# One of the eight comparisons of each one-hot, made on ScalarE (ACT) instead of VectorE (DVE) while the tables are loaded

## The chip, the cores and the metric

The kernel runs on one core of a Trainium2 chip. The metric is the device time in microseconds (us) of one execution. The engines are TensorE (PE; PEld is its weight load), VectorE (DVE), ScalarE (ACT), GpSimd (POOL) and SyncE (SP).

## The reference

```python
e = stack([tbl_f[ids[:, f]] for f in range(26)], axis=1)      # 2048 x 26 x 128, float32
sd = einsum('bfd,bd->bf', e, dense)
ss = einsum('bfd,bgd->bfg', e, e)
z = concatenate([dense, sd, upper triangle of ss (325 pairs), dense], axis=1)
h = maximum(z @ W_top1 + b_top1, 0)                            # 512
h = maximum(h @ W_top2 + b_top2, 0)                            # 256
y = h @ W_top3                                                 # 2048 x 1
```

For each of 2048 samples 26 rows of 128 numbers are looked up in 26 tables, every pair of rows and every row with the dense features is multiplied, and a small network of three layers follows.

## The kernel before

**Two ways of looking up.** Sixteen tables are read by GpSimd: line 396 is an indirect DMA that brings one row for each of 128 samples. There are 8 groups of 256 samples, two tiles of 128 in each, and 16 tables, so 256 such gathers, one after the other in GpSimd's queue. They go into a ring of three tiles of `E`. The other ten tables have 1000 rows each and are kept in SBUF. A row of such a table is picked by a matrix product with a one-hot: partition p holds the rows 8p to 8p+7, and the chunk c of the one-hot is 1 where the sample's id equals 8p+c. Each chunk is one comparison of 128x256 on DVE (line 701, function `make_onehot`), eight a table and group. TensorE then makes 16 products a table and group (line 414, `pick`), since each table is held as two float32r parts, `table_hi` and `table_lo`.

**The loading phase.** In its first 45 us or so the kernel brings the ten tables through a ring of three raw buffers. For table n: SP's queue loads the raw table (a load waits for the `table_lo` of table n-3) and the ids as a row broadcast to all partitions (a ring of six). ACT makes `table_hi` (line 666). DVE makes the eight comparisons and then `table_lo` = raw - `table_hi` (line 783). PE waits for both and picks (a ring of three one-hots). Between tables ACT also copies out what was picked (`copy_picked`, line 581) and PE's transposes of the gathered rows (`copy_rows`, line 572), issues the loads of the first layer's weights after table 4, and splits them after table 8. All five engines go through their lists strictly in order.

**The groups.** In group g PE transposes the gathered rows (line 433), multiplies the pairs (line 451), runs the three layers, and picks for group g+1 in between. The transposes of the second tile of group g stand at its start and those of the first tile of group g+1 in its middle. A run of transposes (four tables, the last run one) waits for the gathers of its tables. The products of pairs go to HBM and come back as `zT` in another order before layer 1 (line 474).

## Time and profile before

| | |
|---|---|
| median of 3 runs | 364.74 us (363.92 to 365.83) |
| the profiled execution | 363.74 us, of which the span of instructions is 361.9 us |
| PE busy | 323.1 us, 89% of the span |
| POOL busy | 247.7 us, 68% |
| DVE busy | 262.3 us, 72% |
| ACT busy | 146.1 us, 40% |

A share of busy time is a mean over the whole span. Here the loading phase (0 to 45 us) has DVE at 94 to 100% from 10 to 40 us and PE at 59 to 80%, and the groups from 60 us to 335 us have PE at 99 to 100%. What an engine waited for stands in brackets behind a row of the timeline.

### The profile page before, as it was taken

The numbers are of one execution on the slowest core, as the hardware profiler recorded it, in microseconds if no ns is written. First come the engines' busy times: TensorE is split into PE (matmuls) and PEld (weight loads), VectorE is DVE, ScalarE is ACT, GpSimd is POOL, SyncE is SP. The second block draws the span as 40 slices with busy tenths as digits, with TensorE's granted clock in tenths as the row PEclk, the third lists the DMA queues.
The fourth block names the chain that finished last, engine by engine and source line by source line (L and its number), as shares of the span: only waits on it lengthen the run. The fifth ranks groups of instructions, "written<-read, shape, count | busy, mean of one in ns | idle before, by whom it ended". The sixth has DMA issues, their size and how long they took to land.

```text
span 361.9 us, 10309 instructions
## 1 busy us (share of the span) xinstructions
PE 323.1 (89%) x4194; PEld 309.8 (86%) x4194; DVE 262.3 (72%) x745; ACT 146.1 (40%) x246; POOL 247.7 (68%) x260
## 2 busy tenths in 40 slices
PE   0776589999999999999999999999999999999255
PEld 0675479999999989999999999998999899997254
DVE  4999997978769577967698777967796868832012
ACT  2364554253525253435415452435343441536103
POOL 5777777777777777777777777777777777772000
PEclk9999999999999999999999999999999999999859
DMA  5999696573365436483459736454656345320310
GB/s 164 246 277 364 160 118 161 141 123 95 78 172 109 129 85 169 121 112 94 114 155 98 121 80 170 123 122 82 161 126 113 92 95 156 80 57 24 100 27 0
DMA packets 41559, 45.36 MB, mean 125 GB/s; under 512 B 21664, under 2 KB 34600, under 8 KB 41512
## 3 DMA queue, kind: packets, MB, share of 16 engines
q1 hardware_dynamic: 28021, 22.92, 30.7%
q0 software_dynamic: 8192, 16.79, 17.6%
q10 hardware_dynamic: 5299, 4.98, 4.7%
q8 instruction: 33, 0.54, 0.6%
q14 instruction: 14, 0.11, 0.1%
HBM read 38.47 MB, written 6.20 MB: 123 GB/s over the span
## 4 chain that ended last, share of the span: by engine, by line
POOL 63%; issue 21%; PE 9%; DMA 3%; ACT 1%; SPq 1%; DVE 1%; ACTq 0%; POOLq 0%
POOL E L396 63%; PE bank_H L474 2%; PE bank_E L414 2%; PE bank_G L451 2%; DMA squares<-shared 1%; SPq L287 1%; DMA E<-in_tbl,idx 1%; PE bank_H L480 1%; DMA idx<-in_idx 1%; DMA zT<-squares 1%; PE bank_H L496 0%; PE bank_T L433 0%; PE bank_G L496 0%; ACT h1T_hi L633 0%; PE bank_T L522 0%
## 5 line engine op out<-in xcount | busy, mean ns | idle before, releaser
L396 POOL DMA_INDIRECT E<-in_tbl,idx x256 | 247.5, 967 | 80.5 <-issue 77.9
L701 DVE TENSOR_SCALAR onehot<-rows,vid 128x256 fp32r<-128x256 int32 x640 | 200.0, 386 | 22.9 <-PE bank_E L414 18.6
L414 PE MATMUL bank_E<-onehot,table_hi 128*128 128x256 f32 x640 | 160.0, 289 | 20.9 <-DVE table_lo L783 20.9
L414 PE MATMUL bank_E<-onehot,table_lo 128*128 128x256 f32 x640 | 156.9, 284 | 0.0
L414 PEld LDWEIGHTS bank_E<-onehot,table_hi 128*128 128x128 f32 x640 | 123.6, 193 | 23.4 <-DVE table_lo L783 22.7
L414 PEld LDWEIGHTS bank_E<-onehot,table_lo 128*128 128x128 f32 x640 | 123.9, 194 | 0.0
L581 ACT ACTIVATE ET<-bank_E 128x512 f32<-128x512 f32 x40 | 32.8, 820 | 95.3 <-PE bank_E L414 92.3
L451 PEld LDWEIGHTS bank_G<-ET 128*54 128x54 f32 x2048 | 53.8, 130 | 7.3 <-issue 5.2
L451 PE MATMUL bank_G<-ET 128*54 128x54 f32 x2048 | 57.0, 214 | 1.3 <-DVE ET L708 0.9
L594 ACT ACTIVATE shared<-bank_G 119x432 f32<-119x432 f32 x64 | 34.0, 532 | 33.3 <-PE bank_G L451 28.8
L737 DVE TENSOR_TENSOR h1T_lo<-shared,h1T_hi 128x512 fp32r<-128x512 f32 x16 | 11.1, 693 | 33.4 <-ACT h1T_hi L633 33.4
L474 PE MATMUL bank_H<-zT_hi,w1p_hi 128*128 128x256 f32 (+1 forms) x96 | 24.7, 295 | 10.4 <-ACT zT_hi L621 10.4
L474 PEld LDWEIGHTS bank_H<-zT_hi,w1p_hi 128*128 128x128 f32 (+1 forms) x96 | 19.5, 203 | 10.6 <-ACT zT_hi L621 10.6
L474 PE MATMUL bank_H<-zT_hi,w1p_lo 128*128 128x256 f32 (+1 forms) x96 | 24.5, 292 | 0.0
L433 PE MATMUL bank_T<-ident,E 128*128 128x128 f32 x128 | 20.1, 280 | 0.3 <-DMA E<-in_tbl,idx 0.3
L474 PEld LDWEIGHTS bank_H<-zT_hi,w1p_lo 128*128 128x128 f32 (+1 forms) x96 | 19.5, 203 | 0.0
L572 ACT ACTIVATE ET<-bank_T 128x512 f32<-128x512 f32 (+1 forms) x32 | 18.8, 621 | 0.4
L708 DVE COPY ET<-bank_T 128x512 f32<-128x512 f32 x8 | 5.5, 692 | 18.4 <-PE bank_T L433 18.4
L731 DVE TENSOR_TENSOR zT_lo<-zT,zT_hi 128x768 fp32r<-128x768 f32 x8 | 7.7, 968 | 14.8 <-ACT zT_hi L621 14.8
L628 ACT ACTIVATE shared<-bank_H,b_sb 128x256 f32<-128x256 f32 x16 | 6.7, 471 | 24.6 <-PE bank_H L480 24.6
L666 ACT ACTIVATE table_hi<-shared 128x1024 fp32r<-128x1024 f32 x10 | 10.5, 1054 | 13.9 <-DMA shared<-in_tbl 13.9
L433 PEld LDWEIGHTS bank_T<-ident,E 128*128 128x128 f32 x128 | 14.2, 140 | 1.5 <-DMA E<-in_tbl,idx 0.6
(61 smaller groups left out, 293.8 us busy)
## 6 DMA issues: line engine op xcount, KB each, us to landing
rows<-in_rows SPq DMA_DIRECT2D x80, 128.0 KB, 5.8
shared<-in_tbl SPq DMA_DIRECT2D x10, 512.0 KB, 7.2
E<-in_tbl,idx POOLq DMA_INDIRECT x256
squares<-shared ACTq DMA_DIRECT2D x16, 189.0 KB
squares<-shared SPq DMA_DIRECT2D x16, 189.0 KB
zT<-squares SPq DMA_DIRECT2D x62, 26.0 KB
dense<-in_dense SPq DMA_DIRECT2D x8, 128.0 KB
E<-in_w1p ACTq DMA_DIRECT2D x1, 768.0 KB, 8.7
```

The source lines that it names most:

```text
L396: pool.indirect_dma_start(out=E[:, tile % ETILES, table, :], out_offset=None, in_=gathered_tables[table], in_offset=bass.IndirectOffsetOnA ...
L414: last = nc.tensor.matmul(bank[bank_of(("PICK", g, unit))][:, half * GROUP:(half + 1) * GROUP], part[:, k, c * D:(c + 1) * D], onehot[:, n ...
L433: last = nc.tensor.transpose(bank[b][:, k * P:(k + 1) * P], src, ident[:, :])
L451: last = nc.tensor.matmul(bank[b][r0:r0 + PROWS, k * PROWS:(k + 1) * PROWS], pair, pair, start=True, stop=True, tile_position=(0, r0))
L474: nc.tensor.matmul(l1_out(m), w[0:n, c, m * P:(m + 1) * P], zT_hi[0:n, c, :], start=False, stop=False)
L572: nc.scalar.activation(et_slots(u), t_rows(g, u), ACT.Copy).then_inc(bank_empty[bank_of(("T", g, u))], 1)
L581: nc.scalar.activation(ET[:, :, :, s:s + n], bank[b][:, 0:n * GROUP].rearrange("d (f j p) -> d p j f", f=n, j=NJ), ACT.Copy).then_inc(bank ...
L594: nc.scalar.activation(G[:, :, UNIT_P * u:UNIT_P * (u + 1)], bank[b][0:ROWS, 0:UNIT_P * PROWS].rearrange("m (k c) -> m c k", k=UNIT_P), AC ...
L666: nc.scalar.activation(table_hi[:, n, :], raw[:, n % STAGE, :], ACT.Copy).then_inc(hi_ready, 1)
L701: last = nc.vector.tensor_scalar(onehot[:, n % RING, c, :], rows_sb[n % ROWRING][:, :], vid[:, c:c + 1], None, op0=ALU.is_equal)
L731: nc.vector.tensor_tensor(zT_lo[:, :, :], zT[:, :, :], zT_hi[:, :, :].bitcast(F32), op=ALU.subtract).then_inc(z_lo_ready, 1)
L737: nc.vector.tensor_tensor(h1T_lo[:, half, :], h1T[:, half, :], h1T_hi[:, half, :].bitcast(F32), op=ALU.subtract).then_inc(h1_lo_ready, 1)
```

## The change

In the loading phase only (the one-hots of group 0), DVE makes seven comparisons a table, and ACT makes the eighth chunk in two instructions: the absolute value of (id - row number) into a part of `zT` that is not yet used, then the larger of 0 and (1 - that distance), which is 1 where they are equal and 0 elsewhere. `vid` gets two more columns for it. ACT waits for its own first instruction before the second (`distance_ready`), PE waits for ACT's part too (`onehot_act_ready`), and SP's loads of ids wait for ACT having read the old ones.

```diff
@@ sync, load_rows
                     sync.wait_ge(onehot_ready, n - ROWRING + 1)
+                    if n - ROWRING < NX:
+                        sync.wait_ge(distance_ready, n - ROWRING + 1)
@@ tensor, pick
                 pe.wait_ge(onehot_ready, n + 1)
+                if g == 0:
+                    pe.wait_ge(onehot_act_ready, k + 1)
@@ scalar
+            def last_onehot(k):
+                act.wait_ge(rows_loaded[k % ROWRING], 16 * (k // ROWRING + 1))
+                if k >= RING:
+                    act.wait_ge(onehot_used, k - RING + 1)
+                if k >= 2:
+                    act.wait_ge(onehot_act_ready, k - 1)
+
+                nc.scalar.activation(zT[:, k % 2, :], rows_sb[k % ROWRING][:, :], ACT.Abs, bias=vid[:, VC:VC + 1]
+                                     ).then_inc(distance_ready, 1)
+                act.wait_ge(distance_ready, k + 1)
+                nc.scalar.activation(onehot[:, k % RING, ACT_CHUNK, :], zT[:, k % 2, :], ACT.Relu,
+                                     bias=vid[:, VC + 1:VC + 2], scale=-1.0).then_inc(onehot_act_ready, 1)
+
+            act.wait_ge(consts_loaded, 16 * 2)
             for n in range(NX):
                 act.wait_ge(raw_loaded[n % STAGE], 16 * (n // STAGE + 1))
                 nc.scalar.activation(table_hi[:, n, :], raw[:, n % STAGE, :], ACT.Copy).then_inc(hi_ready, 1)
+                last_onehot(n)
@@ vector, make_onehot
-                for c in range(VC):
+                for c in range(VC if g else ACT_CHUNK):
```

ACT's list around the tables 7 to 9, before: `table_hi` is the split of a table, `w1p_hi` that of the first layer's weights.

```order
L666 ACTIVATE table_hi<-shared 128x1024 [waits raw_loaded1]
L666 ACTIVATE table_hi<-shared 128x1024 [waits raw_loaded2]
L673 ACTIVATE w1p_hi<-E 128x1536 [waits w1a_loaded]
L581 ACTIVATE ET<-bank_E 128x256x2 [waits onehot_used]
L666 ACTIVATE table_hi<-shared 128x1024 [waits raw_loaded0]
```

The same piece of ACT's list with the change:

```order
L688 ACTIVATE table_hi<-shared 128x1024 [waits raw_loaded1]
L679 ACTIVATE zT<-rows,vid 128x256 [waits onehot_act_ready,onehot_used,rows_loaded1]
L682 ACTIVATE onehot<-zT,vid 128x256 [waits distance_ready]
L688 ACTIVATE table_hi<-shared 128x1024 [waits raw_loaded2]
L679 ACTIVATE zT<-rows,vid 128x256 [waits onehot_act_ready,onehot_used,rows_loaded2]
L682 ACTIVATE onehot<-zT,vid 128x256 [waits distance_ready]
L696 ACTIVATE w1p_hi<-E 128x1536 [waits w1a_loaded]
L589 ACTIVATE ET<-bank_E 128x256x2 [waits onehot_used]
L688 ACTIVATE table_hi<-shared 128x1024 [waits raw_loaded0]
```

Two instructions follow each `table_hi` and stand ahead of everything that ACT did next, the `table_hi` of the next table among it. The only load of ACT's function table in the list stays the one ahead of the first `table_hi`.

DVE's list for the tables 0 and 1, before:

```order
L701 TENSOR_SCALAR onehot<-rows,vid 128x256 [waits rows_loaded0,consts_loaded]
L701 TENSOR_SCALAR onehot<-rows,vid 128x256 x7
L783 TENSOR_TENSOR table_lo<-shared,table_hi 128x1024 [waits hi_ready]
L701 TENSOR_SCALAR onehot<-rows,vid 128x256 [waits rows_loaded1]
L701 TENSOR_SCALAR onehot<-rows,vid 128x256 x7
```

And with the change:

```order
L724 TENSOR_SCALAR onehot<-rows,vid 128x256 [waits rows_loaded0,consts_loaded]
L724 TENSOR_SCALAR onehot<-rows,vid 128x256 x6
L806 TENSOR_TENSOR table_lo<-shared,table_hi 128x1024 [waits hi_ready]
L724 TENSOR_SCALAR onehot<-rows,vid 128x256 [waits rows_loaded1]
L724 TENSOR_SCALAR onehot<-rows,vid 128x256 x6
```

One comparison a table is gone from DVE; nothing is moved past anything else there. GpSimd's list does not change.

## Rows read from the trace of the kernel before

**Rows 1.** Page: chain that ended last; costliest group.

```profile
POOL 63%; issue 21%; PE 9%; DMA 3%; ACT 1%; SPq 1%; DVE 1%; ACTq 0%; POOLq 0%
L396 POOL DMA_INDIRECT E<-in_tbl,idx x256 | 247.5, 967 | 80.5 <-issue 77.9
```

**Rows 2.** Timeline, GpSimd: start, duration, line, op, count, idle before it.

```profile
3.04 1.08 POOL L396 DMA_INDIRECT E<-in_tbl,idx  x1 [2.60 <-DMA idx<-in_idx]
...
16.94 1.45 POOL L396 DMA_INDIRECT E<-in_tbl,idx  x1 [0.30 <-issue]
...
21.20 1.44 POOL L396 DMA_INDIRECT E<-in_tbl,idx  x1 [0.31 <-issue]
...
40.46 1.42 POOL L396 DMA_INDIRECT E<-in_tbl,idx  x1 [0.30 <-issue]
...
43.44 0.94 POOL L396 DMA_INDIRECT E<-in_tbl,idx  x1 [0.30 <-issue]
44.68 1.96 POOL L396 DMA_INDIRECT E<-in_tbl,idx  x1 [0.30 <-issue]
46.95 0.95 POOL L396 DMA_INDIRECT E<-in_tbl,idx  x1 [0.30 <-issue]
...
327.43 0.95 POOL L396 DMA_INDIRECT E<-in_tbl,idx  x1 [0.30 <-issue]
```

**Rows 3.** Timeline, TensorE's weight loads at the transposes.

```profile
54.43 0.14 PEld L433 LDWEIGHTS bank_H<-ident,E 128*128 128x128 f32 x1 [1.83 <-DMA E<-in_tbl,idx]
...
71.00 0.14 PEld L433 LDWEIGHTS bank_T<-ident,dense 128*128 128x128 f32 x1
...
307.52 0.14 PEld L433 LDWEIGHTS bank_T<-ident,dense 128*128 128x128 f32 x1
...
309.01 0.42 PEld L433 LDWEIGHTS bank_G<-ident,E 128*128 128x128 f32 x4 [0.15 <-DMA E<-in_tbl,idx]
309.99 0.14 PEld L433 LDWEIGHTS bank_T<-ident,E 128*128 128x128 f32 x1 [0.56 <-DMA E<-in_tbl,idx]
```

**Rows 4.** Chain that ended last: start, duration, what.

```profile
307.38 2.52 DMA E<-in_tbl,idx
...
314.16 2.82 PE bank_H L474 x24
...
347.56 4.90 PE bank_H L474 x24
```

**Rows 5.** Timeline, VectorE, loading phase.

```profile
5.74 2.50 DVE L701 TENSOR_SCALAR onehot<-rows,vid 128x256 fp32r<-128x256 int32 x8 [3.90 <-DMA ident<-in_ident]
...
16.34 1.23 DVE L783 TENSOR_TENSOR table_lo<-shared,table_hi 128x1024 fp32r<-128x1024 f32 x1 [0.59 <-ACT table_hi L666]
...
20.57 1.23 DVE L783 TENSOR_TENSOR table_lo<-shared,table_hi 128x1024 fp32r<-128x1024 f32 x1 [0.57 <-ACT table_hi L666]
...
35.47 1.24 DVE L783 TENSOR_TENSOR table_lo<-shared,table_hi 128x1024 fp32r<-128x1024 f32 x1
...
43.42 1.26 DVE L783 TENSOR_TENSOR table_lo<-shared,table_hi 128x1024 fp32r<-128x1024 f32 x1
```

**Rows 6.** Timeline, ScalarE, loading phase.

```profile
15.25 1.06 ACT L666 ACTIVATE table_hi<-shared 128x1024 fp32r<-128x1024 f32 x1 [4.19 <-DMA shared<-in_tbl]
...
34.38 1.06 ACT L666 ACTIVATE table_hi<-shared 128x1024 fp32r<-128x1024 f32 x1 [1.86 <-DMA shared<-in_tbl]
```

**Rows 7.** Page: ScalarE on 128x256 with a bias column.

```profile
L628 ACT ACTIVATE shared<-bank_H,b_sb 128x256 f32<-128x256 f32 x16 | 6.7, 471 | 24.6 <-PE bank_H L480 24.6
```

**Rows 8.** One line's instructions (608): duration ns min/median/max.

```profile
L608 ACT ACTIVATE xT_hi<-ET x8: 642/674/696, 55.0 to 331.5; 128x256 fp32r<-128x256 f32 x8
```

**Rows 9.** Windows: busy time of each engine, clock, DMA share, GB/s.

```profile
20.00:30.00 10.00, 6.87 (x53) 5.95 (x52) 9.43 (x23) 6.18 (x9) 7.85 (x8) 1.00 0.94 305
30.00:40.00 10.00, 5.89 (x45) 5.25 (x44) 10.00 (x25) 5.91 (x8) 7.56 (x9) 1.00 0.89 296
```

**Rows 10.** Timeline, TensorE: the last table's first product.

```profile
44.74 0.39 PE L414 MATMUL bank_E<-onehot,table_hi 128*128 128x256 f32 x1 [2.05 <-DVE table_lo L783]
```

More of the change, by code:

```diff
@@ L83 @@
 WRITES = NJ
+ACT_CHUNK = VC - 1
 H1, H2 = 512, 256
@@ L177, in build @@
         ident = sb("ident", [P, P])
-        vid = sb("vid", [P, VC])
+        vid = sb("vid", [P, VC + 2])
         w1p_hi = sb("w1p_hi", [P, len(CHUNK), H1], F32R)
@@ L230, in build @@
         onehot_ready = sem("onehot_ready")
+        onehot_act_ready = sem("onehot_act_ready")
+        distance_ready = sem("distance_ready")
         onehot_used = sem("onehot_used")
@@ L821 @@
     vid = (VC * np.arange(P)[:, None] + np.arange(VC)[None, :]).astype(np.float32)
+    vid = np.concatenate([vid, -vid[:, ACT_CHUNK:ACT_CHUNK + 1], np.ones((P, 1), np.float32)], axis=1)
     host = {
```

## The prediction

> **What bounds the kernel.** I read the chain that ended last first, because the shares of busy time mislead here: PE is busiest with 89% and POOL has 68%. The chain is POOL for 63% and "issue" for 21% [rows 1]. The issue part is the 0.30 us between one gather and the next, so both are one thing: GpSimd putting out 256 gathers. Their group shows 247.5 us busy and 80.5 us idle, of which 77.9 is "issue", and the other 2.60 is the wait for the first ids at 3.04 [rows 1, 2]. GpSimd never waits for a buffer, for PE or for DVE. It runs from 3.04 to 328.4 us whatever the others do.
>
> Next I read who waits for the gathers. PE's transposes show three such waits after the tables are loaded: 1.83 us at 54.43, for the last gather of the second tile, then 0.15 at 309.01 and 0.56 at 309.99, for the last gathers of the first tile of group 7 [rows 3]. Between them PE runs without one, but it closes in on GpSimd. PE takes (307.52 - 71.00)/6 = 39.4 us a group [rows 3], and GpSimd, from 46.95 to 327.43 in 222 steps, 1.263 us a gather or 40.4 us a group of 32 [rows 2]. PE starts the groups behind GpSimd and catches up with it at group 7. There the chain passes over: the gather of 307.38 lands 2.52 us later, and PE goes on at 309.99 [rows 3, 4]. From there to the end PE's list and the tail set the time.
>
> So there are two gates between the loading phase and the end. At 54.43 anything that PE has won so far is added to a wait of 1.83 us. At 309.99 anything that it has won since is added to a wait of 0.56 us, or 0.71 with the 0.15 before it.
>
> **The change, part by part.** (a) DVE. A table's eight comparisons take 2.50 us [rows 5], so one takes about 0.32, and ten tables save 3.2 us of DVE time. This does not become 3.2 us of an earlier finish even in the loading phase. DVE's `table_lo` waits for ACT's `table_hi` at tables 2 and 3, for 0.59 and 0.57 us [rows 5], and `table_hi` of table 2 waited 4.19 us for the raw table from HBM [rows 6]. At table 7 it starts at 35.47, when `table_hi`, begun at 34.38 after a 1.86 us wait for its DMA, has just ended at 35.44 [rows 5, 6]: no wait is shown, and there is no slack either. The raw loads are held by the DMA engines, which are 94% and 89% busy from 20 to 40 us [rows 9]. A raw load is issued by the `table_lo` of three tables before, so it goes out earlier by what DVE has won by then, but a queue this full gives back only part of it. The savings of tables 0 to 2 are lost at table 2, that of table 3 is lost for the most part, and those of 4 to 7 (1.3 us) shrink at table 7 to between 0 and 0.4. Tables 8 and 9 keep theirs, 0.64. I expect the last `table_lo`, now at 43.42, and PE's last pick, now at 44.74 after 2.05 us of waiting for it [rows 5, 10], 0.6 to 1.0 us earlier; I take 0.7.
>
> (b) ACT. Twenty instructions of 128x256 are added. No row shows an absolute value of integers, nor ACT waiting for itself. The nearest row is 0.471 us for 128x256 with a bias column [rows 7]; above it stands 0.674 for a strided one [rows 8], below it a quarter of the 1.06 of a `table_hi` of 1024 columns [rows 6], 0.26. With 0.03 to 0.3 us for the wait in between, a table costs 0.55 to 1.65, and I take 1.0, the price of the nearest row. Does this fit? From 20 to 40 us ACT is busy 6.18 + 5.91 = 12.1 of 20 us [rows 9], with five tables in it: 12.1 + 5.0 = 17.1, at the upper end 20.3. It fits at my price and is just full at the upper end. Within a table, PE needs ACT's chunk when `table_lo` is ready. DVE takes 1.23 us for that after `table_hi`, and ACT about 1.0 for its chunk, so PE is not held. What is queued behind the two instructions is `copy_picked`, `copy_rows` and the next `table_hi`. The tightest place is after table 4, where ACT also copies two things: the next `table_hi` is 1 us later and about as late as DVE can use it. At table 8 the split of the layer-1 weights stands between, and I reckon `table_hi` of table 9 ready at 41.2 against a DVE that comes for it at 42.7. Cost on the path: 0 to 0.3, inside the 0.7.
>
> (c) The waits of SP for `distance_ready` and the two further columns of `vid`: the distance of table n is there about 1 us after `table_hi` of n, and SP asks for it six rows of ids later. Nothing, at either end.
>
> (d) At the gate of 54.43 the 0.7 us go into the wait, which becomes about 2.5. The gather that it waits for was issued at 43.44 [rows 2] and took some 11 us to land behind the loads of ids and tables. Its issue does not move. Those loads go out up to 0.7 us earlier, so it may land 0 to 0.7 earlier, or as much later if more of them stand in front. Either way the second gate takes it: less than 0.71 later shows nothing at the end, and earlier shows nothing either.
>
> Sum: 363.74 - 3.2 (DVE) + 2.5 (given back to DMA waits in the loading phase) + 0.7 (given back at 54.43) = 363.74 for an execution like the profiled one. That one was 1.00 us under the median, and I add nothing else: 364.7 us.
>
> **The Trainium skill.** All but four of the first 33 gathers take 0.94 to 1.08 us, and four take 1.45, 1.44, 1.42 and 1.96 us [rows 2], while DVE is busy all the time. The Trainium skill, SBUF — State Buffer, "Who interferes with whom", says that a `tensor_scalar` in its two-port mode locks the port pair that GpSimd needs, and GpSimd then blocks. By that rule every comparison taken off DVE frees the engine that bounds this kernel. The trace speaks against it for these comparisons: gathers lie under the 80 of them all along, and 29 do not stretch. It stays as a rival.
>
> **Rivals.** R1, the gates are not there: the whole DVE saving reaches the end, 364.74 - 3.2 = 361.5. For it speaks that PE waits for DVE at each table; against it the three waits for gathers, and that GpSimd's chain has no gap. 3%.
>
> R2, GpSimd is held up less. If the four long gathers fell to 0.95, GpSimd would be 0.50 + 0.49 + 0.47 + 1.01 = 2.5 us earlier at gate 2, and 1.5 us at gate 1, where three of them come before. PE would then leave gate 1 1.5 us earlier and gate 2 at most 1.5 + 0.7 = 2.2 earlier: 362.5. Against it: two of the four begin while DVE does a subtraction, which the change keeps. 5%.
>
> R3, the other side: ACT becomes what the loading phase waits for, because the absolute value of integers or the wait on itself is dear. With c us a table, 12.1 + 5c passes 20 us at c = 1.6. Over ten tables each further us of c costs 10 us, but the first 1.83 + 0.71 = 2.5 us of PE's delay vanish in the gates. At c = 2.1 PE is 5 us late, and the end is 5 - 2.5 = 2.5 later: 367.2. It decides from c = 1.85 on. For it speaks that ACT's slack after table 4 is used up; against it that even the dearest row of this size gives 1.65. 4%.
>
> R4, the tail. PE idles while the pairs go through HBM, and its clock falls to 1.2 GHz there: the 24 products of line 474 take 4.90 us in group 7, against 2.82 in group 6 [rows 4]. If that falls otherwise by chance or by the shift, the end moves by up to 2.1 us. The change does not alter the idle time, so this is spread and no effect: 6%, half in each direction, and only a third of it over 1.8 us.
>
> **Numbers.** The forecast, that nothing can be measured, has 82%, R1 3, R2 5, R3 4, R4 6. A difference under 0.5% (1.8 us) can't be told from none. Faster: R1 3, R2 4, R4 1 = 8%. Slower: R3 3, R4 1, and 2 for unseen trouble in the crowded DMA queues = 6%. Same: 86%. The range 363.2 to 366.0 takes the spread of the runs before, 363.92 to 365.83, and 0.7 below it for a gate that GpSimd passes a little earlier.
>
> **What would show it.** In the profile after: DVE's blocks of comparisons at about 2.2 us; its waits for `table_hi` at tables 2 and 3 longer, about 0.9, and a new one at table 7; ACT's pair at about 1.0 us a table; PE's last pick of the phase at 44.0; the wait at about 54.4 grown to some 2.5; PE released at about 310 by a gather; GpSimd's last gather at 327 to 328. I am wrong if PE's wait at 54 us is gone or its time moved by over 1 us with the end following, or if GpSimd's last gather starts over 1 us away from 327.4.

## The result: slower by 1.2%, and the profile after

The changed kernel takes 369.02 us (median of 4 runs, 368.13 to 373.46), the kernel before 364.33 us (4 runs, 363.62 to 365.83). The ratio is 1.0124, with a 95% interval of 1.0085 to 1.0162. The profiled execution took 368.63 us with a span of 366.7 us, against 363.74 and 361.9 before: 4.8 us more span. Medians here and below are of all executions, while ratios and intervals leave out the few that ran in the chip's slower state, into which any kernel can fall.

The page of the kernel after, its chain by engine and the group of the gathers (busy us, mean ns, idle before them):

```profile
POOL 55%; PE 20%; issue 19%; DMA 3%; ACT 1%; SPq 1%; DVE 1%; ACTq 0%; POOLq 0%
L402 POOL DMA_INDIRECT E<-in_tbl,idx x256 | 252.9, 988 | 80.2 <-issue 77.7
```

GpSimd's list is the same 256 gathers, and its idle time is still the 0.30 us before each. But the gathers now take 252.9 us in place of 247.5 [rows 1], and not because each is slower. Nearly all take the 0.94 or 0.95 us of before, and some take up to 1.83. GpSimd's timeline after the change (start, duration, line, idle before):

```profile
9.32 1.83 POOL L402 DMA_INDIRECT E<-in_tbl,idx  x1 [0.30 <-issue]
...
23.46 0.95 POOL L402 DMA_INDIRECT E<-in_tbl,idx  x1 [0.30 <-issue]
24.71 1.76 POOL L402 DMA_INDIRECT E<-in_tbl,idx  x1 [0.30 <-issue]
26.78 0.94 POOL L402 DMA_INDIRECT E<-in_tbl,idx  x1 [0.30 <-issue]
28.02 1.76 POOL L402 DMA_INDIRECT E<-in_tbl,idx  x1 [0.31 <-issue]
30.08 0.95 POOL L402 DMA_INDIRECT E<-in_tbl,idx  x1 [0.30 <-issue]
31.34 1.75 POOL L402 DMA_INDIRECT E<-in_tbl,idx  x1 [0.30 <-issue]
```

Every second gather is long here. Laid beside it, VectorE's timeline of the same stretch:

```profile
9.10 1.23 DVE L806 TENSOR_TENSOR table_lo<-shared,table_hi 128x1024 fp32r<-128x1024 f32 x1 [1.22 <-ACT table_hi L688]
...
21.11 1.22 DVE L806 TENSOR_TENSOR table_lo<-shared,table_hi 128x1024 fp32r<-128x1024 f32 x1 [1.99 <-ACT table_hi L688]
...
24.45 1.21 DVE L806 TENSOR_TENSOR table_lo<-shared,table_hi 128x1024 fp32r<-128x1024 f32 x1
25.57 2.26 DVE L724 TENSOR_SCALAR onehot<-rows,vid 128x256 fp32r<-128x256 int32 x7
27.76 1.21 DVE L806 TENSOR_TENSOR table_lo<-shared,table_hi 128x1024 fp32r<-128x1024 f32 x1
```

Each gather of 1.75 us or more starts 0.22 to 0.27 us after a subtraction `table_lo` has started, and ends 0.81 or 0.82 us after that subtraction ends: 9.10 + 1.23 = 10.33 and 9.32 + 1.83 = 11.15; 24.45 + 1.21 = 25.66 and 24.71 + 1.76 = 26.47. The gathers between two such, which start under comparisons, are not touched. Summed over the first 33 gathers, the time beyond 0.947 us each is 7.0 us after and 2.6 before. Over all 256 it is 10.5 and 5.1 (252.9 and 247.5 less 242.4). The last gather starts at 332.65 in place of 327.43 [rows 2].

Who waits for the gathers: TensorE's weight loads at the transposes, after.

```profile
55.81 0.71 PEld L441 LDWEIGHTS bank_T<-ident,E 128*128 128x128 f32 x4 [3.78 <-DMA E<-in_tbl,idx]
...
74.25 0.14 PEld L441 LDWEIGHTS bank_T<-ident,dense 128*128 128x128 f32 x1
...
233.74 0.42 PEld L441 LDWEIGHTS bank_G<-ident,E 128*128 128x128 f32 x4 [0.67 <-DMA E<-in_tbl,idx]
234.49 0.14 PEld L441 LDWEIGHTS bank_T<-ident,E 128*128 128x128 f32 x1 [0.32 <-DMA E<-in_tbl,idx]
...
275.81 0.14 PEld L441 LDWEIGHTS bank_T<-ident,E 128*128 128x128 f32 x1 [1.96 <-DMA E<-in_tbl,idx]
...
313.37 0.14 PEld L441 LDWEIGHTS bank_T<-ident,dense 128*128 128x128 f32 x1
```

The first gate grew from 1.83 to 3.78 us. GpSimd is late enough that PE catches up with it in groups 5 and 6 (233.74 to 275.81) and no longer in group 7. This gives a ledger against [rows 3]. At the first transposes of group 1, PE is 74.25 - 71.00 = 3.25 us later. In group 5 it waits 0.67 + 0.32, and in group 6 1.96, and its own pace from group to group gives back 0.35. So at 313.37 it is 5.85 later than at 307.52. The 0.71 us that it waited in group 7 before are gone, which leaves 5.1. The span ends 4.8 later, so the tail gives back 0.3.

Not all of the 3.25 us are the wait. The last transposes of the tile are 2.1 us later (56.51 in place of 54.43), and the other 1.2 us come behind them. There PE's granted clock is 0.50, its level of 1.2 GHz, for 3.3 us (the last three numbers of this row of the windows are clock, DMA share and GB/s), where it is 1.00 in the kernel before (54.43 to 57.00):

```profile
55.81:59.07 3.26, 3.26 (x15) 3.26 (x16) 2.10 (x7) 0.85 (x2) 2.35 (x4) 0.50 0.37 85
```

PE had made no product from 52.2 to 55.81. These 1.2 us do not reach the end: PE waits for GpSimd in groups 5 and 6, and would only have waited longer there.

The loading phase, as far as the forecast spoke of it: ACT's pair after a `table_hi`.

```profile
6.72 1.28 ACT L688 ACT_TABLE_LOAD   x1 [6.72 <-DMA shared<-in_tbl]
8.01 1.06 ACT L688 ACTIVATE table_hi<-shared 128x1024 fp32r<-128x1024 f32 x1
8.98 0.49 ACT L679 ACTIVATE zT<-rows,vid 128x256 f32<-128x256 int32 x1
9.50 0.51 ACT L682 ACTIVATE onehot<-zT,vid 128x256 fp32r<-128x256 f32 x1
```

The pair costs 9.50 + 0.51 - 8.98 = 1.03 us, and DVE's seven comparisons 2.26. The last table's first product starts at 44.62, in place of 44.74 [rows 10].

### The profile page after: what moved, and what is told of

It reads as the page before. It is cut to its first block, busy times and chain, and to the rows that moved or that the text cites. A ratio compares the mean times of both kernels' runs of the same rounds, so it can differ in the third digit from the quotient of the medians.

```text
span 366.7 us, 10344 instructions
## 1 busy us (share of the span) xinstructions
PE 325.9 (89%) x4194; PEld 312.5 (85%) x4194; DVE 258.9 (71%) x735; ACT 155.1 (42%) x266; POOL 253.1 (69%) x260
## 4 chain that ended last, share of the span: by engine, by line
POOL 55%; PE 20%; issue 19%; DMA 3%; ACT 1%; SPq 1%; DVE 1%; ACTq 0%; POOLq 0%
POOL E L402 55%; PE bank_E L422 7%; PE bank_G L459 4%; PE bank_H L482 3%; DMA squares<-shared 1%; DMA E<-in_tbl,idx 1%; PE bank_T L441 1%; PE bank_H L488 1%; SPq L291 1%; PE bank_H L504 1%; PE bank_G L504 1%; DMA idx<-in_idx 1%; PE bank_H L441 1%; DMA zT<-squares 0%; PE bank_H L473 0%
## 5 line engine op out<-in xcount | busy, mean ns | idle before, releaser
L402 POOL DMA_INDIRECT E<-in_tbl,idx x256 | 252.9, 988 | 80.2 <-issue 77.7
L724 DVE TENSOR_SCALAR onehot<-rows,vid 128x256 fp32r<-128x256 int32 x630 | 197.4, 387 | 24.3 <-PE bank_E L422 20.1
L422 PE MATMUL bank_E<-onehot,table_hi 128*128 128x256 f32 x640 | 161.9, 292 | 17.4 <-DVE table_lo L806 17.4
L422 PE MATMUL bank_E<-onehot,table_lo 128*128 128x256 f32 x640 | 158.8, 287 | 0.0
L422 PEld LDWEIGHTS bank_E<-onehot,table_hi 128*128 128x128 f32 x640 | 125.2, 196 | 19.5 <-DVE table_lo L806 19.0
L422 PEld LDWEIGHTS bank_E<-onehot,table_lo 128*128 128x128 f32 x640 | 125.3, 196 | 0.0
L482 PEld LDWEIGHTS bank_H<-zT_hi,w1p_hi 128*128 128x128 f32 (+1 forms) x96 | 19.2, 200 | 10.5 <-ACT zT_hi L629 10.5
L441 PE MATMUL bank_T<-ident,E 128*128 128x128 f32 x128 | 20.9, 286 | 7.8 <-DMA E<-in_tbl,idx 7.7
L806 DVE TENSOR_TENSOR table_lo<-shared,table_hi 128x1024 fp32r<-128x1024 f32 x10 | 12.1, 1212 | 5.0 <-ACT table_hi L688 5.0
```

The source lines that it names most:

```text
L402: pool.indirect_dma_start(out=E[:, tile % ETILES, table, :], out_offset=None, in_=gathered_tables[table], in_offset=bass.IndirectOffsetOnA ...
L422: last = nc.tensor.matmul(bank[bank_of(("PICK", g, unit))][:, half * GROUP:(half + 1) * GROUP], part[:, k, c * D:(c + 1) * D], onehot[:, n ...
L441: last = nc.tensor.transpose(bank[b][:, k * P:(k + 1) * P], src, ident[:, :])
L482: nc.tensor.matmul(l1_out(m), w[0:n, c, m * P:(m + 1) * P], zT_hi[0:n, c, :], start=False, stop=False)
L724: last = nc.vector.tensor_scalar(onehot[:, n % RING, c, :], rows_sb[n % ROWRING][:, :], vid[:, c:c + 1], None, op0=ALU.is_equal)
L806: nc.vector.tensor_tensor(table_lo[:, n, :], raw[:, n % STAGE, :], table_hi[:, n, :].bitcast(F32), op=ALU.subtract).then_inc(lo_ready, 1)
```

## The experiments

The expectations call the reading above P: a gather that starts while DVE is in a subtraction is held up to that one's end. The rivals were ACT's new work, DVE's lost comparison by itself, and later on the landing of the gathers. "Held time" below is what the gathers take beyond 0.947 us each, over the first 33 / all 256. Ratios are to the kernel before on the same chip, with the 95% interval. Its median was 365.21, 365.25, 365.43 and 364.96 us in the four sets of experiments and 364.33 us beside the result, so kernels of different sets are compared by their ratios.

### Seven comparisons and nothing on ACT

```diff
-                last_onehot(n)
+            nc.vector.memset(onehot[:, :, ACT_CHUNK, :].bitcast(F32), 0.0)
```
(with the waits of PE and SP for ACT's part removed as well; the kernel leaves out the ids of one chunk in eight in group 0)

> The kernel after without ACT's part: DVE makes seven comparisons in the loading phase, the eighth chunk of the one-hot is set to zero once and stays so, so the picks of group 0 leave out an eighth of the ids. ACT's list is that of before. Theory P (a subtraction of DVE with two sources in SBUF that is already running when a gather comes to its own SBUF access holds GpSimd until it ends, and DVE's shorter period of 3.3 us puts the subtractions where they hold it, against 3.75 us = three gathers before): still about 369 us, first 33 gathers stretched by 6 to 7 us in sum, as after. Theory A (ACT's twenty instructions are what costs): about 364.5 us, gathers stretched by about 2.6 us as before. Theory Q (the earlier or later loads in the DMA queues cost, and the gathers' own time is not the point): 369 us with gathers stretched by 2.6 us only.

Measured: 368.97 us, 1.0124 (1.0072 to 1.0175), held time 6.7 / 9.9. ACT's twenty instructions are acquitted: without them the kernel is just as slow. ACT's new wait for the constants is still in this kernel; the early load of the function table below takes it away. DVE and GpSimd of this kernel:

```profile
24.71 1.21 DVE L802 TENSOR_TENSOR table_lo<-shared,table_hi 128x1024 fp32r<-128x1024 f32 x1
...
28.02 1.20 DVE L802 TENSOR_TENSOR table_lo<-shared,table_hi 128x1024 fp32r<-128x1024 f32 x1
```
```profile
24.98 1.76 POOL L400 DMA_INDIRECT E<-in_tbl,idx  x1 [0.30 <-issue]
...
28.29 1.75 POOL L400 DMA_INDIRECT E<-in_tbl,idx  x1 [0.30 <-issue]
```

The same 0.27 us after the subtraction's start, table for table, with seven comparisons between.

### Eight comparisons and ACT's work besides

```diff
-                nc.scalar.activation(onehot[:, k % RING, ACT_CHUNK, :], zT[:, k % 2, :], ACT.Relu,
+                nc.scalar.activation(xT_hi[:, :], zT[:, k % 2, :], ACT.Relu,
...
-                for c in range(VC if g else ACT_CHUNK):
+                for c in range(VC):
```

> The kernel after with all eight comparisons back on DVE; ACT still makes its two instructions a table, but writes the second into a tile that nothing reads (xT_hi, not yet in use). All waits stay. Theory P: DVE's period is 3.75 us again and the subtractions fall beside the gathers' accesses: about 364.5 us (363.5 to 366), first 33 gathers stretched by 2 to 3 us. Theory A: about 369 us. Theory Q: 364.5 us.

Measured: 367.15 us, 1.0034 (1.0003 to 1.0064), held time 3.5 / 7.7. GpSimd and DVE:

```profile
9.38 1.96 POOL L402 DMA_INDIRECT E<-in_tbl,idx  x1 [0.30 <-issue]
...
25.08 0.94 POOL L402 DMA_INDIRECT E<-in_tbl,idx  x1 [0.30 <-issue]
```
```profile
25.07 1.27 DVE L806 TENSOR_TENSOR table_lo<-shared,table_hi 128x1024 fp32r<-128x1024 f32 x1
...
28.82 1.27 DVE L806 TENSOR_TENSOR table_lo<-shared,table_hi 128x1024 fp32r<-128x1024 f32 x1
```

With eight comparisons the subtractions are 3.75 us apart, and a gather starts 0.01 us behind one and is not held. Most of the loss is gone with one comparison more on DVE, although DVE does more. P had forecast 366 at most, and the time is 1 us above that. The trace has one more hold, at table 0 (ACT's wait for the constants makes that table later), and a late landing at group 7, both below; what each is worth was not separated.

### Another operation for the subtraction

```diff
-                nc.vector.tensor_tensor(table_lo[:, n, :], raw[:, n % STAGE, :],
-                                        table_hi[:, n, :].bitcast(F32), op=ALU.subtract).then_inc(lo_ready, 1)
+                nc.vector.tensor_scalar(table_lo[:, n, :], raw[:, n % STAGE, :].bitcast(I32), 0.0, None,
+                                        op0=ALU.mult).then_inc(lo_ready, 1)
```

> The kernel after with the ten subtractions of table_lo replaced by an operation of one source (the raw table read as integers, times zero), same size and nearly the same time; the low part of the tables is left out. Theory P: with one source nothing holds the gathers: the first 33 are stretched by under 2 us (the four subtractions of the weights are left), GpSimd's last gather starts at 326 to 328 us against 332.65 after, and the time is 363 to 365 us. If the operation uses both ports of its one source (its duration would be about half, 0.6 us) the gathers would still be held, for less. Theory A and theory Q: about 369 us.

Measured: 366.69 us, 1.0037 (1.0009 to 1.0065), held time 3.0 / 6.4. (The kernel leaves out the low part of the tables.) The operation with one source takes 0.69 us for 1024 columns in place of 1.22, and still holds:

```profile
34.21 0.69 DVE L806 TENSOR_SCALAR table_lo<-shared 128x1024 fp32r<-128x1024 int32 x1 [0.78 <-ACT table_hi L688]
```
```profile
34.35 1.36 POOL L402 DMA_INDIRECT E<-in_tbl,idx  x1 [0.30 <-issue]
```

The gather ends at 35.71, 0.81 us after the operation's end at 34.90. So two sources are not needed for a hold, and it lasts until the DVE instruction ends. This is the case that the expectation had named: about half the duration, and the gathers still held. The time, 366.69 in place of 363 to 365, missed the expectation; holds of 0.28 to 0.45 us stay at four tables.

### The subtraction in four pieces, one behind the other

```diff
+                for q in range(4):
+                    cols = slice(q * VC * D // 4, (q + 1) * VC * D // 4)
+                    low = nc.vector.tensor_tensor(table_lo[:, n, cols], raw[:, n % STAGE, cols],
+                                                  table_hi[:, n, cols].bitcast(F32), op=ALU.subtract)
+                low.then_inc(lo_ready, 1)
```

> The kernel after with each table_lo made in four subtractions of 256 columns in place of one of 1024; the result is the same, DVE's period grows by about 0.1 to 0.2 us a table. Theory P: a gather is held at most to the end of one piece (0.33 us), so no stretch is over about 0.2 to 0.3 us, the first 33 are stretched by 1 to 3 us in sum, and the time is 363.5 to 366 us. If GpSimd can't get in between the pieces, the stretches stay at 0.8 us and the time at 369. Theory A and theory Q: about 369 us.

Measured: 365.71 us, 1.0001 (0.9973 to 1.0029), held time 3.2 / 6.6. The loss is gone in the median; its profiled execution, 368.43 us, is the longest of the ten. Not every gather gets in between two pieces:

```profile
12.54 1.42 DVE L808 TENSOR_TENSOR table_lo<-shared,table_hi 128x256 fp32r<-128x256 f32 x4
```
```profile
13.27 1.50 POOL L402 DMA_INDIRECT E<-in_tbl,idx  x1 [0.30 <-issue]
```

This one starts in the third piece and is held to the end of the fourth (12.54 + 1.42 = 13.96; 13.27 + 1.50 = 14.77, again 0.81 later). Pieces lined up can act as one.

### Pieces put between comparisons

The next three kernels put a comparison between every two pieces. With the change:

```diff
-            def make_onehot(g, k):
+            def make_onehot(g, k, pieces=()):
...
-                for c in range(VC if g else ACT_CHUNK):
+                chunks = VC if g else ACT_CHUNK
+                for c in range(chunks):
+                    q = c - (chunks - len(pieces))
+                    if q >= 0:
+                        pieces[q]()
...
+                make_onehot(0, n, [lambda q=q: low(q) for q in range(4)])
```

> The kernel after, each table_lo in four pieces of 256 columns, one ahead of each of DVE's last four comparisons of that table (so no two subtractions stand side by side). Same result. Theory P (a two-source subtraction that runs when a gather comes to its SBUF access holds GpSimd to its end; the comparisons hold it for 0.1 us at most): the first 33 gathers are stretched by 1 to 2.5 us in sum (the weights' subtractions are left whole), none by over 0.3 us within the ten tables, GpSimd's last gather starts at 326.5 to 328.5 us, and the time is 363.5 to 365.5 us, 1% under the kernel after. Against it, theory C (the stretches are a by-product; what costs is ACT's and DVE's changed timing of the loads): 368 to 369 us.

The same with the kernel before (eight comparisons, ACT without a part):

```diff
-                make_onehot(0, n)
+                make_onehot(0, n, [lambda q=q: low(q) for q in range(4)])
```

> The kernel before with the same interleaving of comparisons and pieces of table_lo (eight comparisons). Theory P: the whole subtractions of before already fell beside the gathers' accesses except at tables 2 and 3, so little is won: first 33 gathers stretched by 1.5 to 2.5 us against 2.6, DVE's loading phase 1 to 2 us longer, time 364 to 366 us, same as before.

And in the kernel before with `zT_lo` of the groups in three pieces as well:

```diff
+                    part = nc.vector.tensor_tensor(zT_lo[:, c, :], zT[:, c, :], zT_hi[:, c, :].bitcast(F32),
+                                                   op=ALU.subtract)
...
+                    make_onehot(g + 1, 9, [lambda c=c: low_z(c) for c in range(3)])
```

> As the one before, and in every group the subtraction zT_lo (768 columns) in three pieces, one ahead of each of the last three comparisons of the tenth one-hot. Theory P: the stretches of 0.54 us at zT_lo in the groups go (1 in the profile of before, 4 to 5 in other profiles), GpSimd's last gather starts at or before 327 us; 363 to 365 us. If the later zT_lo holds PE in layer 1 (it comes 0.7 us later, PE has 2.8 us of other products first) the time rises by up to 0.5 us a group.

Last, all of it in the changed kernel, with ACT's wait for the constants moved behind the first `table_hi`:

```diff
+                if k == 0:
+                    act.wait_ge(consts_loaded, 16 * 2)
...
-            act.wait_ge(consts_loaded, 16 * 2)
...
+                make_onehot(0, n, [lambda q=q: low(q) for q in range(4)])
```

> The kernel after with all three: table_lo in pieces between the comparisons, zT_lo in pieces between comparisons, and ACT's wait for the constants behind its first table_hi, so that the load of its function table comes back to the idle start (3.8 us in the kernel before, 6.7 us after). Theory P: the first 33 gathers stretched by 1 to 2 us, GpSimd's last gather at 325.5 to 327.5 us, the loading phase of PE 0.5 to 1 us shorter than before, and the time 362 to 364.5 us: as fast as the kernel before or up to 0.6% faster, and 1 to 1.5% faster than the kernel after. Theory C: 368 us.

| | median us | ratio | held time | first transposes of group 1 |
|---|---|---|---|---|
| before | 364.33 | | 2.6 / 5.1 | 71.00 |
| after | 369.02 | 1.0124 | 7.0 / 10.5 | 74.25 |
| pieces, after | 366.30 | 1.0030 (1.0002 to 1.0057) | 1.9 / 7.0 | 73.46 |
| pieces, before | 366.19 | 1.0016 (0.9985 to 1.0047) | 1.5 / 7.1 | 74.44 |
| pieces and `zT_lo`, before | 366.32 | 1.0038 (1.0007 to 1.0068) | 1.4 / 6.4 | 72.64 |
| all, after | 366.66 | 1.0043 (1.0014 to 1.0072) | 1.6 / 6.4 | 73.42 |

With the change, held time in the loading phase falls from 7.0 to 1.9, and the ratio from 1.0124 to 1.0030: the direction is P's again, and not the 368 to 369 us of theory C. But the four times are all above P's ranges (365.5, 366, 365 and 364.5 at most), the second by 0.2 us. Held time falls below that of the kernel before, and the time does not. One reason is on DVE: a piece of 256 columns between comparisons.

```profile
24.29 0.41 DVE L811 TENSOR_TENSOR table_lo<-shared,table_hi 128x256 fp32r<-128x256 f32 x1
24.63 0.34 DVE L728 TENSOR_SCALAR onehot<-rows,vid 128x256 fp32r<-128x256 int32 x1
```

From one start to the next such a piece takes 0.34 us, four 1.36, against 24.45 to 25.57 = 1.12 for the whole subtraction. The last piece of the last table ends at 46.89, against 43.36 + 1.21 = 44.57 with the change. The other is PE's granted clock. From 45 to 55 us it is 0.78 and 0.88 in the pieces before, and 1.00 in the pieces and `zT_lo` before; the two have the same loading phase, and start group 1 at 74.44 and 72.64. The pieces after have 0.66 from 40 to 45 us. So of the 1.6 to 3.4 us by which these kernels come to group 1 later than the kernel before, 1.6 stand at full clock. After 60 us PE of none of the four waits for a gather any more, so now PE's own list sets the end. What GpSimd gains is not worth anything below that.

### The early load of ACT's function table, alone

```diff
+                if k == 0:
+                    act.wait_ge(consts_loaded, 16 * 2)
...
-            act.wait_ge(consts_loaded, 16 * 2)
```

> The kernel after with one wait moved: ACT waits for the constants behind its first table_hi in place of ahead of it, so that the load of its function table stands in the idle start again. The first table_hi ends about 1.1 us earlier (9.07 us after). Theory P (a two-source subtraction running when a gather comes to its SBUF access holds GpSimd, and DVE's period of 3.31 us = two gathers and one hold of 0.81 locks it there): the hold at the first table moves or goes, those of the following ones stay, 5 to 7 us of stretch in the first 33 gathers; 367.5 to 369 us. If the late function table was the cause of the loss: 365 us.

Measured: 371.82 us, 1.0146 (1.0089 to 1.0204), held time 4.9 / 7.9. The expectation of 367.5 to 369 is missed. The held time is 2.6 us less, the last gather starts at 329.96, and yet nothing is won against the change (1.0124; the intervals overlap). So the late function table was not what cost. The chain that ended last has a new link, and so has PE:

```profile
269.42 7.49 DMA E<-in_tbl,idx
```
```profile
276.95 0.18 PEld L441 LDWEIGHTS bank_T<-ident,E 128*128 128x128 f32 x1 [4.80 <-DMA E<-in_tbl,idx]
```

The gather was issued in time but landed 7.49 us after its start, where others take some 2.5 (2.52 in [rows 4]). SP's queue in this kernel shows what stands beside it (SPq: start, time of issuing, line, loads):

```profile
263.95 4.55 SPq L291 DMA_DIRECT2D zT<-squares  x11
268.54 15.30 SPq L337 DMA_DIRECT2D rows<-in_rows  x7
```

A series of loads of ids, each broadcast to 128 partitions, starts 0.9 us before that gather. In the changed kernel itself the same series starts at 272.10 and a gather of 271.90 lands 3.86 us later. It is the one that PE waits for at 275.81 (this row is of the chain of the changed kernel):

```profile
271.90 3.86 DMA E<-in_tbl,idx
```

### Later gathers, nine comparisons, halves

Three kernels try the timing of the two engines against each other. The first delays the gathers of the kernel before by two small writes of GpSimd:

```diff
+                if g == 0:
+                    pool.wait_ge(idx_loaded[0], 16)
+                    nc.gpsimd.memset(pad[:, 0:4], 0.0)
+                    nc.gpsimd.memset(pad[:, 4:8], 0.0)
```

> The kernel before with GpSimd's list begun 0.1 to 0.3 us later (two memsets of four numbers behind the wait for the first ids), everything else the same. This shifts the phase between gathers and subtractions once. Theory P with a lock: one or two gathers are held, then the subtractions fall beside them again, since eight comparisons and one subtraction take 3.75 us = three gathers: 2.6 to 4.5 us of stretch in the first 33, 364.5 to 366.5 us. If the phase at the start alone decided it (no lock): up to 9 holds of 0.8 us, and 368 to 371 us.

Measured: 365.46 us, 0.9995 (0.9967 to 1.0023), held time 2.7 / 6.8. One gather is caught, and the next ones pass:

```profile
8.33 1.75 POOL L401 DMA_INDIRECT E<-in_tbl,idx  x1 [0.30 <-issue]
10.39 0.94 POOL L401 DMA_INDIRECT E<-in_tbl,idx  x1 [0.30 <-issue]
11.64 0.94 POOL L401 DMA_INDIRECT E<-in_tbl,idx  x1 [0.30 <-issue]
```

The position at the start did not decide it here: the hold itself moved GpSimd to where it was not held again.

The second adds a ninth comparison a table to the kernel before; its output is not used:

```diff
+                if g == 0:
+                    dve.wait_ge(onehot_ready, n)
+                    last = nc.vector.tensor_scalar(xT_lo[:, :], rows_sb[n % ROWRING][:, :], vid[:, 0:1], None,
+                                                   op0=ALU.is_equal)
```

> The kernel before with a ninth comparison a table on DVE, into a tile that nothing reads yet (its output is not used). DVE's loading phase is 3 us longer, the period 4.0 to 4.1 us, which is no multiple of a gather. Theory P: the subtractions no longer fall beside the gathers: 3.5 to 6 us of stretch in the first 33 against 2.6 before, GpSimd's last gather at 328.5 to 331 us, and PE's loading phase 3 us later, of which the wait for the second tile's gathers takes 1.8 or more: 366 to 369 us. Without such holds (only DVE's time counts): 365 to 366.5 us and stretches as before.

Measured: 365.34 us, 1.0003 (0.9978 to 1.0029), held time 3.1 / 6.1. The expectation of 366 to 369 is missed. DVE and GpSimd:

```profile
24.98 1.21 DVE L787 TENSOR_TENSOR table_lo<-shared,table_hi 128x1024 fp32r<-128x1024 f32 x1
...
28.82 1.21 DVE L787 TENSOR_TENSOR table_lo<-shared,table_hi 128x1024 fp32r<-128x1024 f32 x1
```
```profile
25.98 1.03 POOL L396 DMA_INDIRECT E<-in_tbl,idx  x1 [0.30 <-issue]
...
29.81 1.03 POOL L396 DMA_INDIRECT E<-in_tbl,idx  x1 [0.30 <-issue]
```

This miss gave the rule that the first experiments lacked. A table takes 28.82 - 24.98 = 3.84 us, three gathers of 1.25 take 3.75, and GpSimd is held for just the 0.08 that are missing, at the very end of a subtraction. DVE and GpSimd run in step, and what the hold costs is the distance from a whole number of gathers: 3.75 with eight comparisons, held 0; 3.84 with nine, held 0.08; 3.31 with seven, which is two gathers (2.50) and a hold of 0.81. The rule was read off these three kernels afterwards.

The periods are not DVE's own either: the expectation had 4.0 to 4.1 us for nine comparisons. A comparison takes 0.33 to 0.35 us, but the one that starts 0.51 us after a gather's start takes 0.55, as here in the kernel before, with a gather at 25.45:

```profile
25.95 0.55 DVE L701 TENSOR_SCALAR onehot<-rows,vid 128x256 fp32r<-128x256 int32 x1
```

So each engine holds the other, and the length of a round depends on how many gathers start in it.

The third splits the subtraction into two halves with one comparison between (and ACT's table early), and was meant to be faster than both kernels:

```diff
+                if n < NX - 1:
+                    low(n, 0, 2)
+                    between = lambda n=n: low(n, 1, 2).then_inc(lo_ready, 1)
```

> Meant to beat both kernels: the kernel after with ACT's wait moved as in the first of this call, and each table_lo in two halves of 512 columns with the first comparison of the next table between them, the last table's whole, and the first piece of the weights' subtractions behind table 9. Theory P: a hold is at most 0.5 us, 2 to 3.5 us of stretch in the first 33, GpSimd's last gather at 327 to 329 us, DVE's loading phase not longer than before: 363.5 to 366 us, that is as fast as before and 1% faster than after. Being faster than before by over 0.5% would need the holds in the groups to go too, which it doesn't touch.

Measured: 366.83 us, 1.0047 (1.0024 to 1.0069), held time 4.3 / 6.9. It is not. The holds under halves are 0.27 to 0.52 us, one under the last table's whole subtraction is 1.04, and PE reaches group 1 at 73.36, with a granted clock of 0.54 from 40 to 45 us.

### The loads of ids spread out

To test the late landings, three of the ten loads of the next ids are issued ahead of the reads of `zT`, with ACT's function table early, then in the kernel before, then in the changed kernel and nothing else:

```diff
+                load_next_rows(range(NX * (g + 2) - 1, NX * (g + 2) + 2))
...
-                load_next_rows(range(NX * (g + 2) - 1, NX * (g + 3) - 1))
+                load_next_rows(range(NX * (g + 2) + 2, NX * (g + 3) - 1))
```

> The kernel y5 (after, with ACT's function table loaded early) with three of the ten id loads of a group issued ahead of the reads of zT in place of behind them, so that the burst behind them is three loads shorter. Theory B (the burst of id loads makes the gathers behind it land 1.4 to 5 us late, once GpSimd lags behind PE; this is the second part of the loss): the gather at the gate of group 5 lands within 3 us of its start, PE waits there under 2 us in place of 2.1 and 4.8, and the time falls from 371.8 to 366.5 to 369 us. Against it (the late landing has another cause): 370.5 to 373 us.

> The kernel before with the same three id loads issued earlier. The gate's gather stands ahead of the burst there, so theory B expects no change: 364.5 to 366 us; the holds of the gathers stay as they are. If the loads ahead of zT delay its reads, layer 1 comes later in each group and it is up to 0.5 us a group slower.

> The kernel after with the same. Theory B: the landing of the gate's gather falls from 3.9 to about 2.5 us, and the time from 369.0 to 367.5 to 368.3 us; the rest of the loss, GpSimd's 5 us of holds in the loading phase, stays. Against it: 369 us.

Measured: 368.21 us, 1.0076 (1.0038 to 1.0114) with the early table; 364.92, 1.0010 (0.9985 to 1.0036) for the kernel before; 370.01, 1.0138 (1.0091 to 1.0186) for the changed kernel. Held time 6.6 / 9.9, 1.6 / 6.3 and 6.1 / 11.7. Against the early table alone the first one's ratio fell from 1.0146 to 1.0076, with intervals that overlap. PE's wait in group 6 fell from 4.80 to 0.28, and the landing before it from 7.49 to 2.90 us:

```profile
273.59 0.14 PEld L442 LDWEIGHTS bank_T<-ident,E 128*128 128x128 f32 x1 [0.28 <-DMA E<-in_tbl,idx]
```

So the landing of 7.49 us goes with the series of loads ahead of the gather; that it was half of what the kernel with the early table had lost is likely, and not shown. In the changed kernel the landing in group 6 is 2.85 us too, but it is not faster for it (370.01, expected 367.5 to 368.3): another gather lands late near the end, 4.16 us after its start at 333.78, and there are more holds in the groups.

```profile
337.98 0.14 PEld L442 LDWEIGHTS bank_H<-ident,E 128*128 128x128 f32 x1 [1.88 <-DMA E<-in_tbl,idx]
```

What the burst costs in the changed kernel is therefore not shown. None of the fifteen is measurably faster than the kernel before.

## Why the prediction was wrong, by its own steps

**The step that failed** is the first: "It runs from 3.04 to 328.4 us whatever the others do". GpSimd was never idle for another engine, and that is all that the missing gaps in [rows 2] say. Its gathers were being held inside their own duration by DVE, where no view shows a wait. The forecast saw the four long gathers and had the right mechanism as R2. It argued it away with "two of the four begin while DVE does a subtraction, which the change keeps". The subtractions are kept, but the change moves them against the gathers, from 3.75 us apart to 3.31. That two of the four fell into a subtraction was evidence for it, and their ends fit: 20.57 + 1.23 = 21.80, and 21.20 + 1.44 = 22.64, 0.84 later; 16.34 + 1.23 = 17.57, and 16.94 + 1.45 = 18.39, 0.82 later [rows 2, 5]. The other two fell into subtractions of the weights, not looked at then (`w1p_lo` at 40.38 for 0.68 us, `w_lo` at 44.61 for 1.22), and end 0.82 and 0.81 after them. All four were holds. The sum had no term for this, where 7.0 - 2.6 = 4.4 us came in the loading phase and 1.0 more later. The forecast's own sign of being wrong, a last gather over 1 us away from 327.4, came true: 332.65. R2's sign was wrong too: it allowed for fewer holds, not for more.

**The comparisons were weighed, and the subtraction was not.** The forecast looked for holds under the comparisons alone, and was right that they hold next to nothing. The gathers of 1.75 and 1.76 us in place of 0.95 stand under `table_lo`. The Trainium skill, SBUF — State Buffer, "Who interferes with whom", says that a DVE instruction with two SBUF inputs contends with a GpSimd instruction that reads SBUF; the trace agrees, with those durations. The same section of the Trainium skill tells of an older probe in which `tensor_tensor` did not stall a DMA, and infers that descriptor generation is left alone. Here a gather, which reads its row numbers from SBUF, is held by it; whether its reading or its writing of descriptors waits is not shown.

**DVE's saving.** Right that it would not reach the end. Of the waits for `table_hi` expected at tables 2 and 3, about 0.9 us, there was none at table 2 and 1.99 at table 3 (21.11), and the new one at table 7 was 1.75 (36.20). PE's last pick came at 44.62, not 44.0, so the gain there was 0.1 us and not 0.7. Not seen at all was a side effect: the wait for the constants stands ahead of ACT's loop, and the load of its function table moved behind it and behind the wait for the raw table. It starts at 6.72 in place of 3.79, and DVE waits 1.22 us at table 0, which is the first hold (9.32, 1.83).

**ACT.** Right: 1.03 us a table against 1.0 forecast, and the kernel with none of its twenty instructions is as slow.

**The gates.** Right that there are two and that PE's time between does not matter. But the forecast held GpSimd fixed ("Its issue does not move") and moved PE. It was GpSimd that moved. The last gather of the second tile starts at 48.68 in place of 43.44. PE now stops one run of transposes earlier (55.81), and makes the last one of the tile at 56.51 in place of 54.43. The second gate came forward to groups 5 and 6, and 1.4 us of the 1.96 there is a gather landing after 3.86 us, not 2.5.

**The tail.** Right: 0.3 us.

**What stays open.** In three kernels (eight comparisons with ACT's work, the four pieces in a row, the later gathers) the gather at the gate of group 7 lands after 3.75 to 3.96 us, where no series of loads stands beside it. The first of them, PE's wait and what SP issued beside the gather of 309.78:

```profile
313.73 0.14 PEld L441 LDWEIGHTS bank_T<-ident,E 128*128 128x128 f32 x1 [2.02 <-DMA E<-in_tbl,idx]
```
```profile
310.10 0.36 SPq L337 DMA_DIRECT2D rows<-in_rows  x1
```

The traces show a single load of ids behind each of the three, issued 0.31 to 0.49 us after the gather's start. In the kernel before it comes 1.06 us after, and the gather lands after 2.52. Where the loads were spread out none is left there, and the same gather lands after 2.41 to 2.49. The 3.86 of the changed kernel has its first load 0.20 us behind. So a series is not needed for a landing of 3.7 to 4.0 us, and one close load may be enough; no run was made to test that. Nor is it the whole: in the two slower kernels with the loads spread out, five gathers land after 3.55 to 4.16 us with no load of ids within a microsecond behind them.

Nor is it shown how the 4.7 us of the result divide between held issue and late landing at 271.90; the holds come first, since with eight comparisons, where most of them are gone, most of the loss is gone too.

## What to carry to other kernels

Where one engine's instructions follow one another without a gap and set the end, look at their durations one by one, and at what each neighbour is doing at the start of each long one. Compare the period of the neighbour's loop with a whole number of its instructions: less work on the neighbour can be worse than more, if the two fall into a step that has a hold in every round. A long DVE instruction is better cut where the cuts cost less than the holds. Four pieces cost 0.24 us a table here: that was less than the holds of the changed kernel (1.0124 to 1.0030), and won nothing in the kernel before (1.0016).

## What the runs showed of the hardware

- **A hold.** A gather on GpSimd that starts while DVE is in a subtraction (0.05 us to about its duration less 0.13 after its start) ends 0.81 to 0.84 us after the subtraction's end, or 0.76 to 0.78 for `xT_lo`. In all traces together 293 gathers start 0.03 us or more into a subtraction with 0.15 us or more to go, and every one is held. The longest under one subtraction is 1.99 us in place of 0.95. Two gathers in the groups, of 2.12 us (255.65 with the early table) and 2.14 (218.13 in the last kernel), stand under a run of comparisons and stay open. A gather that starts within 0.02 us of a whole subtraction is not held, and it is the subtraction that takes 1.27 in place of 1.21 to 1.23 (24.20 and 24.19 in the kernel before; 25.08 and 25.07 in the one above). With pieces of 256 columns 18 such gathers take 1.22 to 1.24.
- **It is not a matter of one shape.** `zT_lo` of 0.95 us holds a gather to 1.48 to 1.54, four times in groups 1 to 4 of the changed kernel, each 31 gathers apart, since 31 x 1.25 + 0.54 = 39.3 is near PE's 39.4 us a group: the two are in step there too. The operation with one source at 0.69 us for 1024 columns holds as well.
- **Not every DVE instruction holds.** A comparison of 256 columns holds a gather only a little (to 1.06 us at 180.84 in the kernel before). A copy out of PSUM (`bank_T` and `bank_H` lie there) holds none, however long it still has to run: of 112 gathers that start 0.03 us or more into one with 0.15 us or more to go, none is stretched. One in the changed kernel:

```profile
94.41 0.67 DVE L731 COPY ET<-bank_H 128x512 f32<-128x512 f32 x1
94.67 0.94 POOL L402 DMA_INDIRECT E<-in_tbl,idx  x1 [0.30 <-issue]
```

- **A lock.** The hold pushes GpSimd to the same place in DVE's next round. With 3.75, 3.84 and 3.31 us a round the hold is 0, 0.08 and 0.81 us, table after table, as long as DVE does not wait for `table_hi` in between.
- **Pieces.** Between two neighbouring pieces a gather gets in sometimes, and sometimes not (1.50 us above, and 2.09 at 40.57 of the same kernel).
- **Landing.** A gather at a gate after 60 us lands 2.4 to 3.4 us after its start in most cases. It takes 3.5 to 4.0 in all eight where a load of ids broadcast to 128 partitions is issued 0.1 to 0.6 us behind it, and in a few others, and 7.49 in the one case with such loads 0.88 and 0.47 us ahead of it. These are readings of traces, not a test.
